# A message product that takes its weights from PSUM in the edge loop of a graph attention layer

**Trace summary.** One profiled execution on the slowest core, in us unless ns is written; L12 is line 12 of the kernel. 1 busy time (PEld: TensorE's weight loads), 2 busy tenths in 40 slices (PEclk: granted clock), 3 DMA queues, 4 the chain that ended last, 5 costly groups with the idle time before them and its releaser, 6 DMA issues. The chain is left out here.

```text
span 4435.1 us, 69317 instructions
## 1 busy us (share of the span) xinstructions
PE 2538.2 (57%) x15043; PEld 2007.4 (45%) x15043; DVE 3134.4 (71%) x8106; ACT 1938.8 (44%) x5940; POOL 2086.3 (47%) x2037
## 2 busy tenths in 40 slices
PE   0011156444666666666665666666663506999996
PEld 0011134322444444444444444444442506999996
DVE  7999977655666666666666666666667746888885
ACT  3000022243545545554544554554552114777774
POOL 0000000006777777777777777777773072222222
PEclk9975578676877787777777778777876557999998
DMA  2000000004444444444444444444442425777775
GB/s 73 0 0 0 1 32 28 11 13 145 129 132 128 128 133 128 128 133 128 127 131 129 128 131 130 128 127 133 128 128 66 186 103 176 211 212 210 210 210 168
DMA packets 257405, 514.65 MB, mean 116 GB/s; under 512 B 57277, under 2 KB 163591, under 8 KB 255569
## 3 DMA queue, kind: packets, MB, share of 16 engines
q0 software_dynamic: 107616, 268.44, 22.6%
q1 hardware_dynamic: 140784, 234.70, 16.5%
q10 hardware_dynamic: 8960, 11.04, 0.7%
HBM read 452.74 MB, written 66.75 MB: 117 GB/s over the span
## 5 line engine op out<-in xcount | busy, mean ns | idle before, releaser
L1055 POOL DMA_INDIRECT rows<-table,indices x1808 | 1803.3, 997 | 1558.4 <-DMA indices<-columns 1010.2
L1259 PE MATMUL ps_sum<-rows,keys 128*128 128x265 f32 x3616 | 1109.7, 458 | 252.4 <-ACT rows L1083 248.9
L1259 PEld LDWEIGHTS ps_sum<-rows,keys 128*128 128x128 f32 x3616 | 774.6, 225 | 489.4 <-ACT rows L1083 215.5
L1083 ACT ACTIVATE rows<-rows 128x64 f32<-128x64 f32 x3616 | 908.2, 338 | 0.0
L1118 DVE TENSOR_TENSOR_SCAN ps_hr<-lane_breaks,ps_hr 16x512 f32<-16x512 f32 x113 | 137.5, 1217 | 467.0 <-PE ps_hr L1235 462.5
L1179 DVE SCALAR_TENSOR_TENSOR acc<-acc,scale,part 128x65 f32 x1808 | 399.0, 283 | 66.5 <-DVE part L1172 17.8
L1669 POOL DMA_INDIRECT sums<-acc,token_i x112 | 179.4, 1601 | 551.8 <-DVE acc L1744 525.0
L1247 PE MATMUL ps_turned<-identb,in_row_t 128*128 128x128 bf16 x1808 | 228.5, 267 | 293.4 <-DVE rows L1141 212.4
L1079 ACT ACTIVATE keys<-ps_turned 128x512 f32<-128x512 bf16 x452 | 265.5, 587 | 253.3 <-PE ps_turned L1247 253.3
L1172 DVE TENSOR_TENSOR part<-ps_sum,scale 128x260 f32<-128x260 f32 x452 | 193.7, 429 | 240.1 <-issue 238.9
L1817 PE MATMUL ps_y<-w_parts,hid 128*128 128x256 f32 x2688 | 337.3, 285 | 11.2 <-DVE hid L1778 8.2
(11 more groups left out here) (334 smaller groups left out, 3939.2 us busy)
## 6 DMA issues: line engine op xcount, KB each, us to landing
acc<-in_L_ffn_W_dram SPq DMA_DIRECT2D x112, 1024.0 KB, 7.2
ranks<-ranks_kept SPq DMA_DIRECT2D x113, 512.0 KB
rows<-table,indices POOLq DMA_INDIRECT x1808
in_slots<-zero SPq DMA_DIRECT2D x8, 1806.0 KB, 19.8
acc<-in_slots SPq DMA_DIRECT2D x56, 258.0 KB
table<-acc ACTq DMA_DIRECT2D x49, 130.0 KB, 1.9
sums<-X SPq DMA_DIRECT2D x7, 896.0 KB, 10.2
X<-in_x_dram SPq DMA_DIRECT2D x6, 1024.0 KB
```

The source lines that it names most:

```text
L1055: pool.indirect_dma_start(rows[:, u, t, 0:TW], None, table, bass.IndirectOffsetOnAxis(indices[:, u, t:t + 1], 0)).then_inc(S[f"gathered{u} ...
L1083: act.activation(heads[:, t, h, 0:HD], heads[:, t, h, 0:HD], ACT.Copy, scale=heads[:, t, h, HD:HP]).then_inc(S["last_messages_made"], 1)
L1259: ins = pe.matmul(ps_sum[:, g, 0:TW + HEADS + 1], in_row[:, g * GT + k, :], rows[:, u, g * GT + k, 0:TW + HEADS + 1], start=(k == 0), stop ...
```

**Timings so far.**

| | before |
|---|---|
| time, median of 3 | 4440.9 us (4438.02 to 4441.99) |
| the profiled execution | 4436.94 us, span 4435.1 us |
| GpSimd, gathers (L1055), 1808 | 1803.3 us, mean 997 ns |
| VectorE, message product (L1186), 452 | 309.8 us, mean 685 ns |
| VectorE, product of sums and scale (L1172), 452 | 193.7 us, mean 429 ns |
| ScalarE, messages (L1083), 3616 | 908.2 us, mean 338 ns |
| TensorE, sums (L1259), 3616 | 1109.7 us, mean 458 ns |
| busy over the span | PE 57%, DVE 71%, ACT 44%, POOL 47% |

**Reference program.**

```python
h = (x @ W).reshape(n, NHEAD, OUT_FEATS)          # 4 heads of 64
e = h_l[row] + h_r[col]
e = jnp.where(e > 0, e, ALPHA * e)
m = jax.ops.segment_max(e, row, num_segments=n)
ex = jnp.exp(e - m[row])
denom = jax.ops.segment_sum(ex, row, num_segments=n)
att = ex / (denom[row] + 1e-16)
msg = att[:, :, None] * h[col]
out = jax.ops.segment_sum(msg, row, num_segments=n)
```

**Modification.** Ahead of the first group's product of a step, VectorE copies the weights of the first two tiles of all four groups (128x32 values) into columns 320 to 327 of each of the four banks of `ps_sum`, which the sums don't use. The four message products then take the weights from there; the features stay in SBUF. The addition of the first group's sums of the step before moves behind that copy, and so behind the wait for the exponential.

```diff
             ps_sum = pb(s2, "ps_sum", [P, GP, 512])
+            weights = ps_sum[:, :, 320:320 + VT * HEADS].rearrange("p g (k h) -> p g k h", k=VT)
...
                     if g == 0:
                         wait(dve, "exp_made", n + 1)
+                        dve.tensor_copy(weights, heads[:, :, :, HD].rearrange("p (g k) h -> p g k h", g=GP)[:, :, 0:VT, :]).then_inc(S["weights_kept"], 1)
+                        if exists(n - 1):
+                            add_sums(n - 1, g)
+                        wait(dve, "weights_kept", n + 1)
                     t = g * GT
                     dve.tensor_tensor(heads[:, t:t + VT, :, 0:HD], heads[:, t:t + VT, :, 0:HD],
-                                      heads[:, t:t + VT, :, HD:HP].broadcast_to([P, VT, HEADS, HD]), ALU.mult).then_inc(S["messages_made"], 1)
+                                      weights[:, g].unsqueeze(3).broadcast_to([P, VT, HEADS, HD]), ALU.mult).then_inc(S["messages_made"], 1)
...
                     for g in range(GP):
-                        if exists(n - 1):
+                        if g and exists(n - 1):
                             add_sums(n - 1, g)
                         messages(n, u, g)
```

More of the change, by code:

```diff
@@ L1006, in attention @@
                      ["ranks_in", "in_row_t_made", "left_copied", "hr_copied", "hr_turned", "so_far_made", "in_group_made", "left_spread", "top_turned", "slot_chain2",
-                      "below_made", "extras_made", "exp_made", "acc_cleared", "in_row_turned", "in_row_kept", "messages_made", "last_messages_made", "summed", "row_chain", "delta_made",
+                      "below_made", "extras_made", "exp_made", "weights_kept", "acc_cleared", "in_row_turned", "in_row_kept", "messages_made", "last_messages_made", "summed", "row_chain", "delta_made",
                       "scale_made", "carried", "part_made", "acc_added", "ready", "finish_chain"])
```

**Predicted.** GpSimd's gathers were taken to bound the edge loop; of their 80 us of stretching, 17 to 25 stay with the mask comparison, so 55 to 63 us go from 4440.9 us. Predicted: 4387 us, range 4370 to 4422.

**Effect.** New time over old: 1.0051, so slower.

| | before | after |
|---|---|---|
| time, median of 5 runs each | 4440.9 us | 4461.0 us (4460.56 to 4465.02) |
| ratio | | 1.0051, 95% interval 1.0037 to 1.0066 |
| gathers on GpSimd, busy | 1803.3 us, mean 997 ns | 1746.8 us, mean 966 ns |
| edge loop, first scan of step 1 to that of step 113 | 2333.5 us, 20.83 a step | 2358.0 us, 21.05 a step |

The kernel is slower by 20.1 us. The last row is 3369.6 - 1036.1 us before and 3396.2 - 1038.2 us after, over 112 steps; it holds 24.5 us, so the loop has the whole change.

The account below looks back on a forecast made before the run.

Parts of the forecast that it names:

- gathers were held by the message product and PSUM frees them: Edge loop: message products with both operands in SBUF stretch gathers, 80 us with the mask comparison; a PSUM operand holds nothing.
- the 55 to 63 us forecast: Gathers on GpSimd: what goes of 80 us of stretching, with 17 to 25 us left to the mask comparison.
- GpSimd set the pace before: Edge loop, 113 steps of 16 gathers: GpSimd never waits for anyone, consumers follow; gathers take 1803.3 us in all.
- VectorE and ScalarE have the 0.78 us a step: Edge loop: slack read from ScalarE's 14.9 us wait in 19 steps; GpSimd's shorter step takes about 0.5 of it.
- the added work (perhaps 0.4 us): VectorE, each step: a copy of about 0.2 us, and the first sums of the step before perhaps 0.4 us later.
- The prediction's way to the other side: Consumer chain delayed 1.0 us a step, needing 0.22 us more than GpSimd does now: 4466 us; slower had chance 0.05.

**Why the prediction was wrong.**

**The outcome.** 4387 us was forecast, with faster at 0.88; it took 4461.0 us against 4440.9. The main cause: the copy, and the first sums of the step before that wait behind it for the exponential, make VectorE's first message product end 0.48 us later (3.32 against 2.84 us behind the start of the exponential, medians), so that TensorE waits for it, and shift the rest of VectorE's step with it. That lengthened the loop of the engines behind the gathers to 21.05 us a step, more than the gathers need. The number that shows it: with the sums put back ahead of the wait, the first group's weights left in SBUF and the copy moved behind its product, the kernel takes 4400.1 us, 61 us less than the changed one (0.9900 of its kernel before against 1.0051, which is 67 us). With the copy and the order kept and all products from SBUF again, it takes 4461.5 us: what was gained on the gathers had become worthless.

**Right: gathers were held by the message product and PSUM frees them.** Their mean fell from 997 to 966 ns, 56.5 us in all, within the 55 to 63 us forecast. With the changed kernel's copy and order and the weights taken from SBUF again it is 997 ns: the operand alone makes the difference. With the PSUM operand alone (no copy) the kernel took 4400.2 us, so the hold was on the path before. The Trainium skill, "SBUF — State Buffer", section "SBUF: two separate sides", tells of a port pair that VectorE and GpSimd share under an exclusive lock, taken by VectorE among others for operations with two inputs in SBUF, against a GpSimd operation that reads SBUF. A gather takes its row numbers from the SBUF tile `indices`. By that rule a product with one input in PSUM leaves the pair alone, and the trace agrees: a gather on which such a product starts within 0.05 to 0.15 us takes 1.01 us in the median, and 1.64 us where both inputs are in SBUF.

**Right: GpSimd set the pace before.** It never waited for anyone in the loop but at the start. Not all of what the gathers save comes through, though: without a copy they were 59.8 us shorter in all and the loop 36.8 us, since the engines behind need 20.51 us a step. That is not the gathers' own pace: 16 of 0.964 us, with 0.30 us of issue ahead of each, are 20.2. And the kernel with the first group's weights in SBUF, whose gathers save only 41.1 us, needs the same 20.51.

**The step that failed: "VectorE and ScalarE have the 0.78 us a step".** The prediction gave the engines behind GpSimd this slack, of which the shorter gathers would take 0.5 us, and set the delay by the added work (perhaps 0.4 us) against the rest. Measured, the slack was 0.32 us a step: without any added work these engines need 20.51 us, against the 20.83 of GpSimd's pace. The shorter gathers (59.8 us over 113 steps, 0.53 a step) used all of it up before the copy came. The 0.78 us was read from ScalarE's wait for gathers ahead of its copy of the logit parts. But TensorE takes that copy only when it has finished the last sums, about 2 us after it is made (median of the kernel before), so most of the wait was free. Where the chain of consumers itself waited for gathers, TensorE's wait for that copy, the total was 37.8 us, of which 20.1 were the first step: 17.7 us, or 0.16 a step. That is too little in turn, as a step behind such a wait is longer too. The margin that the added work met stood elsewhere. ScalarE's messages ended 0.5 us behind VectorE's product, but TensorE starts 0.05 us behind ScalarE's recorded end and 0.35 behind VectorE's, so 0.2 us were left, and the change took 0.48. The size of the delay was guessed well (0.4 us); what it met was not looked up. The prediction's way to the other side gave 4466 us, near the measured time, but by luck: it took a delay of 1.0 us on a slack of 0.78, and the delay was 0.48 on a slack of 0.32.

**Not forecast: TensorE's granted clock fell.** TensorE's first sums start 0.29 us later, but a step takes 0.54 us more than in the kernel without a copy. There the sums are busy for 9.69 us a step (1094.9 us over 113 steps), in the changed kernel for 10.05 (1136.2 us); the work is the same. In the changed kernel's longest steps (21.8 to 22.1 us) the second group's sums run in part at the low level too. The granted clock between 1400 and 3200 us is 0.81 of full speed in both fast kernels and 0.76 to 0.78 in all others. A late start of the first sums isn't needed for that: with the first product ahead of the sums they start on time, at 3.38, and the clock is 0.76. The windows of the changed kernel and of the one without a copy (the clock is the third number from the end):

```profile
1400.00:3200.00 1800.00, 1135.24 (x6152) 825.39 (x6152) 1192.72 (x3944) 904.99 (x3343) 1322.58 (x1370) 0.78 0.45 129
```

```profile
1400.00:3200.00 1800.00, 1125.63 (x6325) 819.41 (x6324) 1197.27 (x3954) 926.09 (x3428) 1361.28 (x1414) 0.81 0.46 132
```

**Not forecast: the loop's turn.** With the changed kernel's operations put in the order copy, first product, sums, the first product is early again (1.29 us) and TensorE starts its first sums on time, yet the kernel takes 4449.6 us. There VectorE reaches the turn of its loop later than before (its last operation of a step starts about 0.9 us later), and its first scan behind the turn is late by up to 0.6 us and more; the step after has a low clock. With copy, then product, in the old order of the sums the same is seen, at 4441.7 us. What makes the turn tight is new with the change: behind the branch that closes its loop, VectorE's next instruction comes 0.2 us later (median of 37 turns) in the kernel before and in the one without a copy, and 3.4 to 3.7 us later in all six others. With the first group's weights in SBUF this too ends before TensorE needs the scan, and costs nothing.

**What stays open.** How the 61 us divide between the first sums, the turn of the loop and the clock isn't settled: they act on each other. With the product ahead of the sums, and so with the first sums on time but VectorE's last operation 0.2 us later still, about 11 us of it come back (4461.0 - 4449.6; 17 us by the ratios 1.0051 and 1.0013); with only the old order back, 19 us (4461.0 - 4441.7). The kernel with the later sums alone (no copy, products from SBUF) costs 37.3 us against its kernel before, with late first sums and hardly a late turn (2 of 37). With copy and order kept and the products from SBUF no turn was late, and every second turn was still followed by a step of 22.0 us. Why a turn that is late by 0.1 to 0.6 us leads to a low clock in some steps and in others not wasn't isolated.

**What to carry to other kernels.**

Ahead of a change that frees the engine that sets the pace, find the period of the others, from the waits that their own chain ends with, not from any wait that names the engine; a wait of an engine that is itself waited for by nobody is no slack. Before putting work ahead of an operation, look up who else its consumer waits for, and by how much that one is later: here 0.2 us were free ahead of the first product, and about 1.3 ahead of the second (it ends at 5.55 us and TensorE starts its sums at 7.20, of which 0.35 are its usual delay behind VectorE). A late start of TensorE can cost more than its length: here 0.29 us went with 0.54 us a step and a granted clock of 0.78 in place of 0.81.

**What was not expected of the hardware.**

- **Code loading came into the loop.** The queue for instructions in the list of queues (packets, MB, share), before and after:

```profile
q14 instruction: 32, 0.25, 0.0%
```

```profile
q14 instruction: 206, 1.69, 0.1%
```

  The kernel without a copy has 31 packets, all others tried 206. In the changed kernel 157 of them fall between 1300 and 3300 us, where the kernel before has none, about five for each turn. The Trainium skill, "Runtime: NRT & Kernel Launch", section "Instruction fetch mechanics", says that a taken branch to code outside of what an engine holds forces a fetch, and the trace agrees so far as the packets come with the turns. They need not cost anything: with the first group's weights in SBUF there are 206 too, at 4400.1 us. But in the six kernels with 206 packets no instruction of VectorE is recorded for 3.4 to 3.7 us (medians of 37 turns) behind the branch that closes its loop, and for 0.2 us in the two with 31 and 32. Whether that costs time depends on how early VectorE reaches the branch. No kernel had the packets without the gap or the gap without the packets; the fetch was not varied alone.
- **TensorE starts sooner behind ScalarE than behind VectorE:** 0.05 us behind the recorded end of the messages, 0.35 us behind that of the product (medians, in the kernels before and after).
- **A gain of 44 us beside a loss of 20 for nearly the same code:** a copy on VectorE and products with weights in PSUM give 4400.1 us or 4461.0 us by what stands ahead of the first product.
